# Block 0 of x loaded and normed by itself; global keys and values copied behind the first transposed block

**Trace summary.** How to read it: one execution, slowest core, us unless ns; L and a number is a source line. 1 busy time by engine, 2 the same in 40 slices (tenths; PEclk the granted TensorE clock), 3 DMA queues, 4 the chain that set the end, 5 groups by cost and what they waited for, 6 DMA issues and landing times.

```text
span 626.7 us, 14336 instructions
## 1 busy us (share of the span) xinstructions
PE 556.0 (89%) x4301; PEld 493.3 (79%) x4301; DVE 340.8 (54%) x1024; ACT 287.7 (46%) x847; POOL 339.4 (54%) x337
## 2 busy tenths in 40 slices
PE   2678999999998887998999999999999999999800
PEld 1578999999997876876888888888888888888700
DVE  7254788888877785843444444444444444444300
ACT  2597888877777782221333333333333333333300
POOL 4911255555544557740667666656666666666720
PEclk9998999999988887998999999999999999999965
DMA  8899969453222322243999999999999999999666
GB/s 275 332 392 406 369 250 361 122 187 112 78 77 69 107 75 97 89 125 106 207 233 237 228 222 238 237 221 228 239 229 230 239 230 224 232 239 221 94 168 134
DMA packets 78337, 127.81 MB, mean 204 GB/s; under 512 B 9969, under 2 KB 63025, under 8 KB 74929
## 3 DMA queue, kind: packets, MB, share of 16 engines
q0 software_dynamic: 26768, 59.00, 38.5%
q1 hardware_dynamic: 49760, 64.51, 34.4%
q10 hardware_dynamic: 1760, 3.69, 1.7%
HBM read 61.98 MB, written 66.06 MB: 204 GB/s over the span
## 4 chain that ended last, share of the span: by engine, by line
PE 79%; ACT 7%; DVE 6%; DMA 3%; issue 2%; POOL 1%; SPq 0%; POOLq 0%; DVEq 0%; ACTq 0%
PE PS L692 18%; PE PS L696 9%; PE PS L707 9%; PE PS L709 9%; PE PS L679 4%; PE PS L528 4%; PE PS L587 3%; ACT SM L769 3%; PE PS L547 3%; PE PS L553 3%; PE PS L611 3%; PE PS L467 2%; DMA acc_a<-YE,dest 2%; PE PS L497 2%; PE PS L626 2%
## 5 line engine op out<-in xcount | busy, mean ns | idle before, releaser
L1303 POOL DMA_INDIRECT acc_a<-YE,dest x66 | 102.6, 1554 | 86.5 <-issue 75.3
L692 PE MATMUL PS<-XET,W 128*128 128x256 f32 x512 | 122.7, 383 | 0.4 <-DVE XET L1167 0.4
L1290 POOL DMA_INDIRECT expert_rows<-XR,slot x96 | 94.9, 988 | 51.0 <-issue 28.7
L1303 POOL DMA_INDIRECT acc_b<-YE,dest x62 | 96.2, 1552 | 46.8 <-issue 43.2
L692 PEld LDWEIGHTS PS<-XET,W 128*128 128x128 f32 x512 | 98.3, 192 | 14.2 <-issue 0.6
L901 ACT ACTIVATE YE<-PS,wsel 128x256 f32<-128x256 f32 x128 | 53.8, 471 | 114.3 <-PE PS L709 114.3
L1176 DVE TENSOR_TENSOR HE<-SL,PS 128x256 f32<-128x256 f32 x64 | 27.0, 421 | 135.5 <-ACT SL L889 135.5
L707 PE MATMUL PS<-W,HE 128*128 128x256 f32 x256 | 76.3, 380 | 0.0
L709 PE MATMUL PS<-W,HE 128*128 128x256 f32 x256 | 76.1, 379 | 0.0
L769 ACT ACTIVATE SM<-SM,smax 128x112 f32<-128x112 f32 x256 | 75.1, 390 | 1.6 <-DVE smax L1014 1.6
L696 PE MATMUL PS<-XET,W 128*112 128x256 f32 x256 | 65.7, 379 | 0.0
(11 more groups left out here) (150 smaller groups left out, 900.4 us busy)
## 6 DMA issues: line engine op xcount, KB each, us to landing
expert_rows<-zero POOLq DMA_DIRECT2D x24, 1088.0 KB, 20.4
W<-in_w SPq DMA_DIRECT2D x64, 368.0 KB, 3.9
XG<-expert_rows SPq DMA_DIRECT2D x64, 272.0 KB, 3.8
W<-in_w SPq DMA_DIRECT2D x64, 128.0 KB, 3.8
W<-in_w SPq DMA_DIRECT2D x64, 48.0 KB, 4.1
acc_a<-zero ACTq DMA_DIRECT2D x1, 2432.0 KB, 15.2
X<-in_x SPq DMA_DIRECT2D x4, 512.0 KB, 7.6
acc_b<-X SPq DMA_DIRECT2D x4, 512.0 KB
```

The lines of the kernel that those rows point to most:

```text
L692: mm = pe.matmul(PS[:, 2 + q, u * MAIN:u * MAIN + n], W1[:, j, d, u * P:(u + 1) * P], XET[:, q, d, 0:n], start=(d == 0), stop=(d == DC - 1))
L1290: pool.indirect_dma_start(rows, bass.IndirectOffsetOnAxis(ap=slot[:, d2 % UN, k:k + 1], axis=0), XR[:, d2 % UN, :], None, bounds_check=EX ...
L1303: pool.indirect_dma_start(target, bass.IndirectOffsetOnAxis(ap=dest[:, e.slot, t:t + 1], axis=0), YE[:, e.slot, t, :], None, bounds_check= ...
```

**Starting point.**

| what | us |
|---|---|
| time, median of 3 runs (lowest to highest) | 631.92 (629.52 to 632.45) |
| the profiled execution's own time | 628.47 |
| its span in the profile | 626.7 |
| TensorE, matmuls busy | 556.0 (89%) |
| VectorE busy | 340.8 (54%) |
| ScalarE busy | 287.7 (46%) |
| GpSimd busy | 339.4 (54%) |

**Computes.**

```python
x = x + attn(layernorm(x), global_tokens, ...)      # itself returns out @ Wo.T + its input
x = x + ffn(layernorm(x), ...)

# attn: xn = layernorm(input) * ln_scale + ln_bias
xg = concatenate([g, xn])                            # g: 16 global tokens
Q, K, V = heads(xg @ Wq.T), heads(xg @ Wk.T), heads(xg @ Wv.T)   # 16 heads of 16
attn = softmax(Q @ K.T / 4 + mask)                   # globals, and the last 32 tokens
# ffn: top 6 of 64 experts by softmax(x @ gate_w.T), capacity 384 rows each
y = sum over chosen experts of weight * (silu(x @ wg.T) * (x @ wu.T)) @ wd.T
y = y + (silu(x @ sh_gate.T) * (x @ sh_up.T)) @ sh_down.T
```

**Patch.** Piece 0 of x is now block 0 alone, is issued ahead of the layer norm's scale and bias, and has statistics and norms of its own; the clearing of the tile `zero` moves behind its statistics. The products of the global tokens go to banks 0 and 1, which the scores use later. ScalarE copies them behind the activations of the first transposed block, and the first scores wait for the copies in place of the first value projection.

```diff
+PIECES = ((0, 1), (1, 3), (4, 4), (8, 4), (12, 4))
...
-        x_loaded = sem2("x_loaded", 4)
+        x_loaded = sem2("x_loaded", len(PIECES))
...
+            def piece(q):
+                t, n = PIECES[q]
+                sp.dma_start(X1[:, t:t + n, :], x[t * P:(t + n) * P, :].rearrange("(t p) d -> p t d", p=P))\
+                  .then_inc(x_loaded[q], 16)
+
+            piece(0)
             sp.dma_start(lns[:, 0, :], ln_s).then_inc(ln_loaded, 16)
             sp.dma_start(lns[:, 1, :], ln_b).then_inc(ln_loaded, 16)
-            for q in range(4):
...
+            for q in range(1, len(PIECES)):
+                piece(q)
...
-                    pe.matmul(PS[:, 6, c * G:(c + 1) * G], wk_s[:, d, c * P:(c + 1) * P], gT[:, d, :],
+                    pe.matmul(PS[:, 0, c * G:(c + 1) * G], wk_s[:, d, c * P:(c + 1) * P], gT[:, d, :],
...
-                mm = pe.matmul(PS[WK:NK, 7, 0:D], gT[:, d, :], wv_s[:, d, :], start=(d == 0), stop=(d == DC - 1),
+                mm = pe.matmul(PS[WK:NK, 1, 0:D], gT[:, d, :], wv_s[:, d, :], start=(d == 0), stop=(d == DC - 1),
...
                     pe.wait_ge(qk_evac, b1 + 1)
-                    if b1 > 0:
+                    if b1 == 0:
+                        pe.wait_ge(glob_evac, 1)
+                    else:
                         pe.wait_ge(s_read, RG * b1)
...
                     pe.wait_ge(xt_evac, a + 1)
-                    if a == 0:
-                        pe.wait_ge(glob_evac, 1)
...
-                if a in (0, NQ):
-                    act.wait_ge(norm_ready, 1 if a == 0 else 2)
+                if a in (0, 1, NQ):
+                    act.wait_ge(norm_ready, min(a, 2) + 1)
...
             normalise(0)
-            act.wait_ge(glob_done, 1)
-            gk = PS[:, 6, 0:DC * G].rearrange("p (c g) -> p c g", c=DC)
...
+            def globals_in():
+
+                act.wait_ge(glob_done, 1)
+                gk = PS[:, 0, 0:DC * G].rearrange("p (c g) -> p c g", c=DC)
+                for t in range(UN):
+                    for k in range(NB):
+                        if t < 2:
+                            act.copy(KW[:, t, :, k, WK:NK], gk)
+                        a = act.copy(VW[WK:NK, t, k, :, 0:HD], PS[WK:NK, 1, 0:D].rearrange("p (h v) -> p h v", h=H))
+                a.then_inc(glob_evac, 1)
...
                     i.then_inc(xt_evac, 1)
+                if a == 0:
+                    globals_in()
...
-            dve.memset(zero[:, :], 0.0).then_inc(zero_ready, 1)
...
-            for q in range(4):
+            for q, (first, n) in enumerate(PIECES):
                 dve.wait_ge(x_loaded[q], 16)
...
                 if q == 0:
+                    dve.memset(zero[:, :], 0.0).then_inc(zero_ready, 1)
+                if q == 1:
...
-            norms(0, NQ)
+            norms(0, 1)
+            norms(1, NQ - 1)
```

More of the change, by code:

```diff
@@ L346, in _ @@
         def _(sp):
+            def piece(q):
[3 more added lines that the diff above has]
+            piece(0)
             sp.dma_start(lns[:, 0, :], ln_s).then_inc(ln_loaded, 16)
             sp.dma_start(lns[:, 1, :], ln_b).then_inc(ln_loaded, 16)
-            for q in range(4):
-                n = NT // 4
-                sp.dma_start(X1[:, q * n:(q + 1) * n, :], x[q * n * P:(q + 1) * n * P, :].rearrange("(t p) d -> p t d", p=P))\
-                  .then_inc(x_loaded[q], 16)
+            for q in range(1, len(PIECES)):
+                piece(q)
             chunk = "(c p) n -> p c n"
@@ L947, in end @@
                     assert self.n == self.per, (self.n, self.per)
-            for q in range(4):
+            for q, (first, n) in enumerate(PIECES):
                 dve.wait_ge(x_loaded[q], 16)
-                for t in range(q * NQ, (q + 1) * NQ):
+                for t in range(first, first + n):
                     dve.bn_stats(stats[:, t, :], X1[:, t, :]).then_inc(stat1, 1)
-                for t in range(q * NQ, (q + 1) * NQ):
+                for t in range(first, first + n):
                     dve.wait_ge(stat1, t + 1)
@@ L1023, in step @@
                     dve.wait_ge(vo_done, c + LC + 1)
-                    if c in (0, NQ):
-                        dve.wait_ge(norm_ready, 1 if c == 0 else 2)
+                    if c in (0, 1, NQ):
+                        dve.wait_ge(norm_ready, min(c, 2) + 1)
                     x1 = X1[:, c, :]
```

**After the run.** The edit saved 1.5% of the run time.

The changed kernel takes 621.51 us (median of 4 runs, 620.10 to 623.67); the kernel before took 632.18 us beside it (4 runs, 629.52 to 634.43). The ratio is 0.985, with a 95% interval of 0.9815 to 0.9883: 1.5% faster. The profiled execution took 622.45 us and its span is 620.7 us, against 628.47 and 626.7 us before, so this pair of traces holds 6.0 us of the gain. One of the 50 runs of the kernel before that this text draws on, at 634.67 us, was in a slower state and is left out of the ratios and the means.

A forecast was written before the change was run, and what follows sets the result against it. The prediction took the start to be bound by latency, a chain of small steps up to the first scores. 631.9 us less 5.5 is 626.4; a few tenths lost give 626.7 us, range 623.8 to 631.0.

The forecast's parts named there:

- the mechanism: At the start, block 0's norm and the copies leave the chain; TensorE's queue becomes the limit; copies hide beside the projections.
- the first term: At the start, block 0 normed alone lets transposes begin when the global products end, 10.89 us: 3.1 us gained.
- a few tenths lost on the way: Behind the start, the 5.5 us gain is passed on nearly whole; small losses make 626.4 into 626.7 us.
- the base of the sum: Whole kernel before the change: 631.9 us, from which the forecast subtracted the 5.5 us gain.
- The other term: At the start, the 3.28 us of ScalarE copies move out of the chain, beside the projections: 2.5 us gained.
- the clock: TensorE, shifted work draws one more low-clock stretch: about 10 us lost, 636 us; slower by over 0.5% given 0.05.

**Why the prediction was wrong.**

**The measured outcome and its main cause.** The kernel went from 632.2 to 621.5 us because the first projections start some 7 us earlier, and all that follows moves with them. In two traces of each kernel they start at 18.05 and 17.82 us before, at 10.99 and 10.40 us after, 7.2 us apart in the mean. From there to the end of the last matmul it takes 575.5 and 576.8 us before, 575.7 and 577.1 us after. The rest of the 10.7 us between those medians is the scatter of four runs each, as shown below.

**Right: the mechanism.** The forecast was that block 0's norm and the copies both leave the chain at the start, that TensorE's queue becomes its limit, and that the copies hide beside the projections. All three held. With only the copies moved (627.9 us), the way from the transposes to the projections shortened by 2.51 us; with only block 0 loaded and normed alone (625.6 us), the transposes started at 9.52 instead of 13.96 us; with both, ScalarE had finished the copies and still waited 0.45 us for TensorE.

**Wrong: the size of the first term.** The forecast kept the end of the global products at 10.89 us, where the profile before had it, let the transposes start there, and so reached 12.5 us for the projections and a gain of 5.5 us. But that end is not a constant. The products wait for the weights to land, the weights come over the same 16 DMA engines as x, and the change reorders x's loads. In three traces with the old order the products started at 6.73 to 7.18 us; in three with block 0 first, at 5.18 to 5.88 us. That the reordering does it rests on these two groups; which part of it does is not shown. With the products the transposes moved, to 9.40 and 8.82 us and not to 10.9, and the term was 4.6 to 5.1 us instead of 3.1. The other term, 2.5 us, was right. In the changed kernel the projections follow the products' start by 5.2 us in both traces, and by the same 5.23 us when moving blocks 1 to 3 of x forward put the products at 6.31 us. That ties the projections to the products, and block 0's norm, ready on ScalarE at 7.96 us (forecast: near 9), is not the limit.

**Wrong by less: a few tenths lost on the way, and the base of the sum.** No loss shows up to the last matmul: the two kernels differ there by 0.2 to 0.3 us, two traces of one kernel by 1.3. The base, 631.9 us, was the median of three runs. Over 49 runs of the kernel before, on the chips used, the mean is 630.4 us, with single runs from 624.9 to 635.1; over 10 runs of the changed kernel it is 622.0 us. The difference of 8.4 us has an uncertainty of about 1.2 us (two standard errors). With the first term right, the sum would have been 631.9 less 7.2, or 624.7 us, inside the range of 623.8 to 631.0; from the base of 630.4 us it would have been 623.2, below it. So that the time fell 2.3 us below the range is owed to the term that was too small, to a base that happened to be high, and to the scatter of four runs.

**Not held, as a danger: the clock.** The feared loss was one more slow stretch of TensorE, about 10 us. A slow stretch did appear where TensorE is the limit: in the first trace of the changed kernel, from 74 to 80 us, the granted clock is 0.72, and the step from the sixth to the seventh scores took 15.74 us where the two behind it took 14.12. But the kernel before has such stretches too, at other places (0.72 from 24 to 36 us in its second trace), and in sum there was no more of it: the mean granted clock over the span is 0.949 and 0.944 in the two traces of the changed kernel, 0.950 and 0.944 in the two of the kernel before.

**The scatter, and what stays open.** The runs of the kernel before scatter by 10 us, and most of that goes with the granted clock: with a mean of 0.933 or 0.934 over the span they took 633.9 us or more, with 0.957 or 0.958 they took 625.7 us or less. At equal clock, 0.948 to 0.950, 16 runs of the kernel before took 628.6 us in the mean and 6 of the changed kernel 621.1 us: 7.5 us, with an uncertainty of about 0.9 us. Within that it is the 7.2 us that the traces show at the start; what lies beyond it in the 8.4 us between all runs is no larger than the uncertainties. Why the clock falls more in one execution than in another stays open. So does the time behind the last matmul, which varies between 33.2 and 34.8 us in the kernel before.

**What to carry to other kernels.**

At the start of a kernel, follow the chain back to a load before taking a time in it as given: a load that was not edited can land earlier or later when its neighbours on the DMA engines are reordered. Loading and norming a small first piece, and moving copies behind the work that the next engine waits for, paid in full here, where everything behind is one dependent pipeline. Measure such a shift from one landmark to another (first projection to last matmul), where seven traces of the kernels here differ by 1.6 us, rather than by run times that scatter by 10; where times must do, compare runs of equal granted clock. Two parts of such a change are best sized apart in the trace, since a part worth 2.5 us did not stand out of the times of 10 runs.

**What the runs showed that was not expected.**

Executions of one kernel can take different ways to the same point. In the second trace of the changed kernel the second scores came at 27.31 us instead of 24.77, yet the seventh scores came at 90.08 us in the one and 90.10 us in the other. The windows of the second trace have a low granted clock early, those of the first have 1.00 there and lower stretches later, 0.86 from 36 to 60 us and 0.72 from 74 to 80 us. The columns are stretch, length, busy us of TensorE's matmuls and of its weight loads, of VectorE, ScalarE and GpSimd, then granted clock, DMA share and GB/s; the first fence is the second trace, the second the first:

```profile
12.00:24.00 12.00, 9.56 (x65) 8.50 (x64) 7.06 (x22) 6.60 (x21) 10.42 (x21) 0.80 0.91 337
24.00:36.00 12.00, 10.11 (x84) 8.70 (x84) 4.21 (x6) 9.38 (x30) 8.27 (x15) 0.77 1.02 400
```

```profile
12.00:24.00 12.00, 8.46 (x73) 7.47 (x71) 9.36 (x31) 7.70 (x25) 10.24 (x26) 1.00 0.75 267
...
74.00:80.00 6.00, 6.00 (x64) 5.30 (x61) 4.05 (x10) 3.51 (x12) 4.69 (x5) 0.72 1.01 401
```

The record of the granted clock is also not the whole truth in the first microseconds. In the first trace it is 1.00 throughout the start, but the four matmuls of the first value projection, after 0.9 us of idle, took 2.08 us, and the same four for the next block, 9 us later, 1.10 us:

```profile
10.99 2.08 PE L552 MATMUL PS<-wv_s,xnT 128*128 128x256 f32 x4 [0.90 <-ACT xnT L809]
...
20.01 1.10 PE L552 MATMUL PS<-wv_s,xnT 128*128 128x256 f32 x4 [0.99 <-ACT xnT L809]
```

Nearly twice the time under the same record looks like the lower of the two levels (1.2 and 2.4 GHz) under a record of the upper; it is read from the durations and not tested. The Trainium skill's "TensorE: Matmul & The Clock Gate", section "Seeing it yourself", warns that the clock gate's events in a trace have been seen to be unreliable; these durations agree with the warning.
